# Raw own rows as residual: ScalarE writes the normalised rows, and x is not loaded a second time

## The chip, the cores and the metric

The kernel runs on all 8 cores of one Trainium2 chip as one program. Each core computes half of the query rows of one of the four batches, and no core waits for another. A time is the device time in microseconds (us) of the slowest core. The two runs of the kernel before took 681.0 and 716.34 us, so their median is 698.67 us.

## The reference

```python
xn = layernorm(x)                                # (4, 1024, 1024), eps 1e-5
s  = attention(xn, wq, wk, wv, wo)               # 32 heads of 32, 8 key/value heads, rope, causal
# g: a block on the same xn
x_norm  = layernorm(xn) * in_gamma + in_beta
thought = x_norm[:, -1] @ agg_w + agg_b          # one row for each batch
for _ in range(4):
    t = layernorm(thought) * pn_gamma + pn_beta
    t = gelu(t @ d1_w + d1_b)
    thought = thought + t @ d2_w + d2_b
broadcast = thought @ bc_w + bc_b
gate = sigmoid(xn @ gate_w + gate_b)
g = silu(layernorm(xn + gate * broadcast) * out_gamma + out_beta)
out = x + s * g                                  # x is the raw input
```

Two forms of the same rows of x are needed at the end: the normalised ones inside the last layer norm, and the raw ones in the last addition.

## The kernel before

A core owns 512 rows of queries (`OWN`), held as `NQ` = 4 tiles of 128 rows by 1024 columns. Its work is a list of slots (`SLOTS`, lines 67 to 79). Every engine walks the same list in order and does, slot by slot, what the tables name for it, so the place of an instruction in an engine's queue is fixed by its slot and by the order of the `if` blocks inside the engine's loop. The slots are: `x` (load and normalise x, turn it), `k`, `q`, `v` (projections), `g` (gate), `s` (scores, exponentials and values, 8 groups of 20), `tail`, `o` (the output projection, 4 column chunks by 4 row tiles, with `o7` between chunk 0 and chunk 1) and `end`. Matrix products on float32 data are made from high and low parts, three matmuls for each 128-deep block.

Beside this a serial chain of one row runs (`thought`): matmuls with one column (line 1129) against weights that stream through `ring`, four places of 1 MB. A planner (`place_chain`, lines 163 to 199) sets these pieces into the slots by fixed costs. Its last piece, `bc`, falls into slot 222, which is ("o", 0, 3); it adds the broadcast row into the tile `bcast` (VectorE, line 944). `_bc` is this slot's number. The last slots are then:

- 222 ("o", 0, 3): ScalarE makes the high part of group 7's result (L785) and the fourth sigmoid (L788); VectorE takes statistics of own tile 0 before `bc`, and adds the two halves of `bcast` after.
- 223 ("o7"): TensorE makes four short products, ScalarE copies them out of PSUM into `s_sb` (L792, four copies; here, too, ("o", 1, i) waits on TensorE for the copy of tile i, line 1247). VectorE takes statistics of own tile 1 and normalises it. SyncE issues the second load of x (L550).
- 224 ("o", 1, 0): ScalarE rounds weight chunk W_O+2 to its high part (`high`, L706), VectorE then makes its low part (`low`, L842). SyncE issues the load of chunk W_O+3 only behind that `low`.
- 225, 227, 229, 231: `Z_AT`, the four tiles of the last layer norm on VectorE (L1008 to L1015), with a small power on GpSimd (L604) and the gate times the broadcast of the next tiles there (L618). 226: `high` and `low` of W_O+3.
- 228, 230, 232, 234: `SILU_AT`, the SiLU on ScalarE (L797). From 230 on, `MOST_AT` (GpSimd, L680 and L682, 768 columns) and `REST_AT` (VectorE, L888 and L889, 256 columns; for tile 3 all columns) multiply by s and add x; SyncE stores each tile (L556).

The own rows come in four tiles `xs`, in the order 2, 3, 0, 1 (`XS_ORDER`), loaded around the last `s` slots (L529, L534). In the slots of `XS_AT` (204, 208, 222, 223) VectorE takes their statistics (L822 to L826), waits for GpSimd's power (L604) and writes the normalised rows over the raw ones (L998). The raw rows are loaded again into `x_again`, a tile of 2 MB over the first two places of `ring`, after the last use of the ring. In the `x` slots the same normalisation is done in another way: GpSimd makes the power (L575) and minus mean times rstd (`nmx`, L578), and ScalarE applies both in one activation (L726).

Of the kernel before, what the change touches and what calls it, by code (L numbers as in the profile page):

```python
# [10 lines left out]
ALU = mybir.AluOpType  # L11
# [3 lines left out]
P = 128  # L15
# [193 lines left out]
_bc = next(s for s, c in enumerate(CHAIN) if ("bc", 1) in c[0] + c[1])  # L209
AGAIN_AT = _bc + 1  # L210
PREP[max(_bc + 1, SLOTS.index(("o", 1, 2)))] = W_O + 3
# [65 lines left out]
def build_kernel(nc, x, x_last, chain_w, main_w, cols, d1_b, gate_b, bc_b, out_g, out_b, rope, masks, pick, out):  # L277
# [3 lines left out]
    with ExitStack() as ctx:  # L281
# [55 lines left out]
        xs = [at(f"xs{i}", RAW_AT + i * D, [P, D])[:] for i in range(2)] + [at("xs2", K_AT, [P, D])[:], at("xs3", KS2_AT, [P, D])[:]]  # L337
        x_again = at("x_again", RING_AT, [P, NQ, D])[:]

# [51 lines left out]
        bc_in, bc_done, vec_in = sem("bc_in"), sem("bc_done"), sem("vec_in")  # L391
        xs_in, xa_in = [sem(f"xs_in{i}") for i in range(NQ)], sem("x_again_in")
        o_done, s_done = sem("o_done"), sem("s_copied")
# [29 lines left out]
        def _(sp):  # L423
# [47 lines left out]
            for s, slot in enumerate(SLOTS):  # L471
# [67 lines left out]
                if slot == ("o", 0, 1):  # L539
# [6 lines left out]
                    load_w(W_O + 2)  # L546
                if s == AGAIN_AT:

                    sp.wait_ge(ring_used, NB)
                    sp.dma_start(x_again, x.rearrange("(i p s) d -> p i s d", p=P, s=SHARE)[:, :, 0, :]  # L550
                                 ).then_inc(xa_in, 16)
                if s in REST_AT:
# [7 lines left out]
        def _(pool):  # L560
# [41 lines left out]
            def tile_rstd(n):  # L602
                pool.wait_ge(ev_done, n + 1)
                nc.gpsimd.tensor_tensor(rstd[:], ve[:], mhalf[:], ALU.pow).then_inc(er_done, 1)  # L604

            def y_norm(g):
# [20 lines left out]
            for s, slot in enumerate(SLOTS):  # L627
# [34 lines left out]
                if s in XS_AT:  # L662
                    tile_rstd(XS_ORDER.index(XS_AT[s]))
                if s in Z_AT:

                    i = Z_AT[s]
                    if i == 0:
                        pool.wait_ge(bc_done, 2)
                        pool.wait_ge(gs_done, NQ)
                        gate_bcast(1)  # L670
                    tile_rstd(NQ + i)
                    if 0 < i + 2 < NQ:
                        gate_bcast(i + 2)
                if MOST_AT.get(s, NQ) < NQ - 1:
                    i = MOST_AT[s]
                    pool.wait_ge(silu_done, i + 1)
                    pool.wait_ge(s_done, NQ * (D // CW - 2) + i + 1)
                    pool.wait_ge(xa_in, 16)
                    A = gate[:, i, 0:MOST]
                    nc.gpsimd.tensor_tensor(A, A, s_sb[i][:, 0:MOST], ALU.mult).then_inc(prod_done, 1)  # L680
                    pool.wait_ge(prod_done, i + 1)
                    nc.gpsimd.tensor_tensor(A, A, x_again[:, i, 0:MOST], ALU.add).then_inc(most_done, 1)  # L682
        @block.scalar
        def _(act):
# [47 lines left out]
            for s, slot in enumerate(SLOTS):  # L732
# [56 lines left out]
                if kind == "o7" or (kind == "o" and slot[1]):  # L789
                    for c, i in ([(0, i) for i in range(NQ)] if kind == "o7" else [slot[1:]]):  # L790
                        act.wait_ge(o_done, c * NQ + i + 1)
                        nc.scalar.activation(s_sb[i][:, c * CW:(c + 1) * CW], pb[i][:, 0:CW], ACT.Copy  # L792
                                             ).then_inc(s_done, 1)
                if s in SILU_AT:
                    i = SILU_AT[s]
                    act.wait_ge(z_done, i + 1)
                    nc.scalar.activation(gate[:, i, :], gate[:, i, :], ACT.Silu).then_inc(silu_done, 1)  # L797
# [13 lines left out]
        def _(dve):  # L811
# [70 lines left out]
            def with_s(i, part, c):  # L882
# [3 lines left out]
                dve.wait_ge(silu_done, i + 1)  # L886
                dve.wait_ge(xa_in, 16)
                link(nc.vector.tensor_tensor(A, A, s_sb[i][:, part], ALU.mult))  # L888
                link(nc.vector.tensor_tensor(A, A, x_again[:, i, part], ALU.add))  # L889

# [61 lines left out]
            for s, slot in enumerate(SLOTS):  # L952
# [40 lines left out]
                if s in XS_AT:  # L993
                    i = XS_AT[s]
                    dve.wait_ge(xs_in[i], 16)
                    statistics(xs[i], mv[:], ve[:], EPS_X, ev_done)
                    dve.wait_ge(er_done, XS_ORDER.index(i) + 1)
                    nc.vector.tensor_scalar(xs[i], xs[i], mv[:, 0:1], rstd[:], ALU.subtract, ALU.mult  # L998
                                            ).then_inc(xs_done, 1)
                if s in Z_AT:  # L1000
# [3 lines left out]
                    if i == 0:  # L1004
                        dve.wait_ge(vec_in, 32)
                        dve.wait_ge(xs_done, NQ)
                        dve.wait_ge(gs_done, NQ)
                        link(nc.vector.tensor_tensor(A, A, bcast, ALU.mult))  # L1008
                    else:
                        dve.wait_ge(gm_done, i)  # L1010
                    link(nc.vector.tensor_tensor(A, A, xs[i], ALU.add))
                    statistics(A, mv[:], ve[:], EPS_F, ev_done)
                    link(nc.vector.scalar_tensor_tensor(A, A, mv[:, 0:1], outg, ALU.subtract, ALU.mult))
                    dve.wait_ge(er_done, NQ + i + 1)
                    nc.vector.scalar_tensor_tensor(A, A, rstd[:], outb, ALU.mult, ALU.add).then_inc(z_done, 1)  # L1015
# [328 lines left out]
```

## Time and profile before

| what | value |
|---|---|
| runs | 681.0 and 716.34 us, median 698.67 us |
| the profiled execution | 681.21 us; its span on the slowest core (5) 679.4 us |
| spans of the 8 cores | 668.1 to 679.4 us |
| busy share of the span | TensorE 86%, VectorE 45%, GpSimd 32%, ScalarE 28% |
| chain that ended last | TensorE 63%, DMA 14%, VectorE 11% |
| second load of x (`x_again`) | 2,048 KB, 8.9 us from issue to landing |

The span runs from the first to the last instruction of core 5; the rest of the 681.21 us lies around it. "Busy" is the time in which an instruction of the engine ran. All stretches below are of core 5 and are counted from the span's start.

### The profile page before, as it was taken

Reading aid. Unit: us, or ns where it says so; the run is one execution under the profiler, and the core shown is the slowest. Engines: PE = TensorE matmul, PEld = TensorE weight load, DVE = VectorE, ACT = ScalarE, POOL = GpSimd, SP = SyncE. Lnnn points to the kernel's source line nnn. Section 1 sums busy time; section 2 is a strip of 40 time slices with the busy share of each in tenths; the row PEclk is TensorE's granted clock in tenths of the full one; section 3 lists DMA queues with packets and bytes.
Section 4 is the critical chain, followed back from the end, with each engine's and each line's share of the span. In section 5 each row is a group of like instructions: output and inputs, shape, how many; then the busy total and the mean of one; then the engine's idle time right before and its main releaser. Section 6 shows DMA issues by size and latency. Waiting matters only on the chain.

```text
span 679.4 us, 9180 instructions; the slowest of 8 cores (668.1 to 679.4 us)
## 1 busy us (share of the span) xinstructions
PE 586.2 (86%) x3597; PEld 306.3 (45%) x3597; DVE 302.7 (45%) x606; ACT 190.1 (28%) x303; POOL 218.9 (32%) x143
## 2 busy tenths in 40 slices
PE   3697999999999999987898989999889986599960
PEld 2564343443377777752342434233333331157960
DVE  5661303213030244312657555465665601355997
ACT  4440202021021111012342434344233453253310
POOL 3401101011010000010635546284727392643354
PEclk9999899989989999996998979799698979599995
DMA  8999999967979999989774999899299969995103
GB/s 238 311 336 337 300 331 269 287 209 226 281 190 301 274 308 347 310 250 294 271 233 139 315 318 305 239 319 325 81 306 341 334 232 284 310 327 230 63 1 124
DMA packets 30747, 178.22 MB, mean 262 GB/s; under 512 B 4080, under 2 KB 4976, under 8 KB 11760
## 3 DMA queue, kind: packets, MB, share of 16 engines
q1 hardware_dynamic: 30448, 177.56, 83.1%
q8 instruction: 29, 0.48, 0.3%
q14 instruction: 14, 0.11, 0.0%
q10 hardware_dynamic: 256, 0.07, 0.0%
HBM read 169.16 MB, written 8.39 MB: 261 GB/s over the span
## 4 chain that ended last, share of the span: by engine, by line
PE 63%; DMA 14%; DVE 11%; issue 5%; POOL 3%; ACT 2%; SPq 0%; DVEq 0%; ACTq 0%; POOLq 0%
PE pb L1033 26%; PE cp L1129 18%; DMA ring<-in_chain_w 10%; PE pa L1047 6%; PE pb L1091 5%; PE pb L1058 4%; DMA raw<-in_main_w 3%; PE tp L1140 2%; DVE junk L872 1%; DVE mxa L879 1%; DMA kept<-in_x 1%; PE pb L1072 1%; POOL rstd L604 1%; DMA qs<-mt 1%; PE pb L1094 1%
## 5 line engine op out<-in xcount | busy, mean ns | idle before, releaser
L766 ACT ACTIVATE pr<-pb 128x512 f32<-128x512 f32 (+1 forms) x160 | 86.0, 555 | 164.6 <-PE pb L1091 94.5
L1033 PE MATMUL pb<-xt,hl 128*128 128x512 f32 x288 | 119.9, 573 | 0.6 <-DVE xt L836 0.6
L593 POOL TENSOR_TENSOR acc<-acc,pr 128x1536 f32<-128x1536 f32 (+5 forms) x48 | 102.4, 2134 | 16.0 <-ACT pr L766 12.7
L872 DVE CUSTOM_DVE_ANT_0 junk<-pa,mask_q 128x256 bf16<-128x256 f32 (+1 forms) x128 | 67.1, 555 | 83.2 <-PE pa L1047 77.2
L1129 PE MATMUL cp<-ring,t_in 128*1 128x512 f32 x576 | 79.5, 626 | 11.2 <-DMA ring<-in_chain_w 6.8
L1033 PEld LDWEIGHTS pb<-xt,hl 128*128 128x128 f32 x288 | 57.4, 209 | 62.5 <-issue 57.9
L1033 PEld LDWEIGHTS pb<-hl,xt 128*128 128x128 f32 x576 | 73.2, 198 | 26.7 <-issue 22.1
L1033 PE MATMUL pb<-hl,xt 128*128 128x256 f32 x576 | 79.6, 292 | 2.1 <-DVE rt L858 1.7
L1091 PE MATMUL pb<-qs,ks 97*128 97x512 f32 (+1 forms) x160 | 74.1, 476 | 7.3 <-DMA qs<-mt 5.7
L1047 PE MATMUL pa<-ks,qs 96*128 96x512 f32 (+1 forms) x192 | 71.7, 421 | 6.9 <-DVE mxa L872 3.8
L1129 PE MATMUL cp<-ring,h_in 128*1 128x512 f32 x416 | 60.8, 663 | 14.2 <-DMA ring<-in_chain_w 14.2
L1091 PEld LDWEIGHTS pb<-qs,ks 97*128 97x128 f32 x160 | 32.1, 205 | 79.4 <-issue 52.2
L641 POOL TENSOR_TENSOR r<-rt,r 128x1024 fp32r<-128x1024 f32 x6 | 14.4, 2400 | 141.3 <-ACT r L751 141.3
L870 DVE TENSOR_REDUCE mxa<-pa 128x1 f32<-128x512 f32 x64 | 42.7, 687 | 19.8 <-PE pa L1047 18.6
L1033 PEld LDWEIGHTS pb<-hl_o,yt 128*128 128x128 f32 x384 | 46.5, 192 | 4.0 <-issue 3.9
L1033 PE MATMUL pb<-hl_o,yt 128*128 128x256 f32 x384 | 48.1, 286 | 0.0
L1058 PE MATMUL pb<-pr,v_sb 128*32 128x64 f32 (+7 forms) x512 | 47.4, 446 | 0.2 <-ACT pr L766 0.2
L1047 PEld LDWEIGHTS pa<-ks,qs 96*128 96x128 f32 x192 | 36.0, 206 | 25.7 <-DVE mxa L872 11.3
L858 DVE TENSOR_TENSOR rt<-pb,cs 128x512 f32<-128x512 f32 x24 | 14.9, 684 | 63.9 <-PE pb L1033 63.9
L716 ACT ACTIVATE fsb<-cp 128x512 f32<-128x512 f32 x22 | 13.1, 597 | 93.1 <-PE cp L1129 93.1
L992 DVE RECIPROCAL rinv<-rinv 128x128 f32<-128x128 f32 x32 | 28.1, 919 | 24.0 <-ACT rinv L781 24.0
L588 POOL COPY acc<-pr 128x256 f32<-128x256 f32 x8 | 3.2, 402 | 90.1 <-ACT pr L766 90.1
(113 smaller groups left out, 525.3 us busy)
## 6 DMA issues: line engine op xcount, KB each, us to landing
ring<-in_chain_w SPq DMA_DIRECT2D x124, 1024.0 KB, 9.2
raw<-in_main_w SPq DMA_DIRECT2D x10, 1024.0 KB, 11.8
qs<-q_scratch SPq DMA_DIRECT2D x24, 256.0 KB, 9.5
kept<-in_x SPq DMA_DIRECT2D x8, 512.0 KB, 6.9
q_scratch<-r SPq DMA_DIRECT2D x8, 512.0 KB, 13.6
raw_o<-in_main_w SPq DMA_DIRECT2D x4, 1024.0 KB, 11.8
kept<-in_chain_w SPq DMA_DIRECT2D x3, 1024.0 KB, 14.0
k_scratch<-r SPq DMA_DIRECT2D x4, 512.0 KB, 15.7
```

What stands on the lines that cost most here:

```text
L593: nc.gpsimd.tensor_tensor(acc[:, :, SUB * j:OWN], acc[:, :, SUB * j:OWN], piece(j), ALU.add).then_inc(add_done, 1)
L641: nc.gpsimd.tensor_tensor(r2, rt[:, 0:2, :], f32(r1), ALU.subtract).then_inc(r2_done, 1)
L766: nc.scalar.activation(piece(j)[:, :, c0:c0 + w], st[n % len(st)][:, 0:REP * w] .rearrange("p (h t) -> p h t", h=REP), ACT.Exp, scale=SCAL ...
L858: last = nc.vector.tensor_tensor(rt[:, o, :], banks[e], table[c], ALU.mult)
L870: last = nc.vector.tensor_reduce(top, at_, AX.X, ALU.max)
L872: last = nc.vector.tensor_tensor_reduce(out=junk[:, k % 2, n * w:(n + 1) * w], in0=at_, in1=mask_q[:, 512 - w:512], scale=1.0, scalar=3 * ...
L992: nc.vector.reciprocal(part, part).then_inc(rv_done, 1)
L1033: last = nc.tensor.matmul(bank, lhs[a](k), rhs[c](k), start=(k, a, c) == (0, 0, 0), stop=(k, a, c) == (KT - 1, 1, 0))
L1047: last = nc.tensor.matmul(pa[k % 2][:, m * w:(m + 1) * w], qs[g % 3][0:QR, h, i * P:(i + 1) * P], ks[g % 3][0:QR, k0:k0 + w], start=True, ...
L1058: last = nc.tensor.matmul(yp[h * HD:(h + 1) * HD, q0:OWN], v_sb[:, j, g * HD:(g + 1) * HD], p[:, h, :], start=(j == 0), stop=(j == NJ - 1))
L1091: last = nc.tensor.matmul(bank, ks[g % 3][:, j * P:(j + 1) * P], qs[g % 3][:, :, q0:q0 + w], start=True, stop=not diag)
L1129: last = nc.tensor.matmul(cp[r:r + 1, :], lhs(kh * PARTS + part), place[:, kh, nb * 512:(nb + 1) * 512], start=start, stop=stop)
```

## The change

Own rows stay raw in `xs`. VectorE only takes their statistics, and keeps them for each tile in `mvx` and `vex`. GpSimd makes the power and `nmx` for each tile, two small instructions in place of one. ScalarE writes the normalised rows into a tile of their own (`xn_own`, in the place that `x_again` had), tile i in slot `_bc` + i, that is in slots 222 to 225. Each of these waits until the ring is used up and until all four tiles' `nmx` are there (`xr_done` at `NJ + NQ`). The layer norm reads `xn_own`, the last additions read `xs`, and the second load of x is gone with its wait on SyncE.

```diff
--- before.py
+++ after.py
@@ -207,7 +207,7 @@
 
 
 _bc = next(s for s, c in enumerate(CHAIN) if ("bc", 1) in c[0] + c[1])
-AGAIN_AT = _bc + 1
+XN_AT = {_bc + i: i for i in range(NQ)}
 PREP[max(_bc + 1, SLOTS.index(("o", 1, 2)))] = W_O + 3
 Z_AT = {max(_bc + 1, SLOTS.index(("o", 1, 1))) + 2 * i: i for i in range(NQ)}
 SILU_AT = {s + 3: i for s, i in Z_AT.items()}
@@ -335,7 +335,7 @@
         s_sb = [at(f"s{i}", X_AT + 4 * KT * CW + i * D, [P, D])[:] for i in range(2)]
         s_sb += [v_sb[:].rearrange("p j c -> p (j c)")[:, i * D:(i + 1) * D] for i in range(2)]
         xs = [at(f"xs{i}", RAW_AT + i * D, [P, D])[:] for i in range(2)] + [at("xs2", K_AT, [P, D])[:], at("xs3", KS2_AT, [P, D])[:]]
-        x_again = at("x_again", RING_AT, [P, NQ, D])[:]
+        xn_own = at("x_again", RING_AT, [P, NQ, D])[:]
 
         ident, ident16 = sb("ident", [P, P]), sb("ident16", [P, P], BF16)
         mask_q, mask_k = sb("mask_q", [P, 512], BF16), sb("mask_k", [P, SUB], BF16)
@@ -389,7 +389,7 @@
         ln_sum, lv_done, lr_done, t_done = sem("ln_sum"), sem("ln_var"), sem("ln_rstd"), sem("t_done")
         hp_done, h_done = sem("h_sum"), sem("h_done")
         bc_in, bc_done, vec_in = sem("bc_in"), sem("bc_done"), sem("vec_in")
-        xs_in, xa_in = [sem(f"xs_in{i}") for i in range(NQ)], sem("x_again_in")
+        xs_in, xo_done = [sem(f"xs_in{i}") for i in range(NQ)], sem("own_var")
         o_done, s_done = sem("o_done"), sem("s_copied")
         xs_done, ev_done, er_done, z_done, silu_done, prod_done, most_done, a_done = (
             sem(f"o_{n}") for n in ("x_norm", "var", "rstd", "z", "silu", "prod", "most", "sum"))
@@ -544,11 +544,6 @@
 
                     wait_low(sp, W_O)
                     load_w(W_O + 2)
-                if s == AGAIN_AT:
-
-                    sp.wait_ge(ring_used, NB)
-                    sp.dma_start(x_again, x.rearrange("(i p s) d -> p i s d", p=P, s=SHARE)[:, :, 0, :]
-                                 ).then_inc(xa_in, 16)
                 if s in REST_AT:
 
                     i = REST_AT[s]
@@ -602,6 +597,14 @@
             def tile_rstd(n):
                 pool.wait_ge(ev_done, n + 1)
                 nc.gpsimd.tensor_tensor(rstd[:], ve[:], mhalf[:], ALU.pow).then_inc(er_done, 1)
+
+            def own_rstd(i):
+                n = XS_ORDER.index(i)
+                pool.wait_ge(xo_done, n + 1)
+                nc.gpsimd.tensor_tensor(rsx[:, i:i + 1], vex[:, i:i + 1], mhalf[:], ALU.pow).then_inc(xp_done, 1)
+                pool.wait_ge(xp_done, NJ + n + 1)
+                nc.gpsimd.tensor_scalar(nmx[:, i:i + 1], mvx[:, i, 0:1], rsx[:, i:i + 1], -1.0, ALU.mult, ALU.mult
+                                        ).then_inc(xr_done, 1)
 
             def y_norm(g):
 
@@ -660,7 +663,7 @@
                 if s in LOW_AT:
                     y_low(LOW_AT[s])
                 if s in XS_AT:
-                    tile_rstd(XS_ORDER.index(XS_AT[s]))
+                    own_rstd(XS_AT[s])
                 if s in Z_AT:
 
                     i = Z_AT[s]
@@ -668,18 +671,18 @@
                         pool.wait_ge(bc_done, 2)
                         pool.wait_ge(gs_done, NQ)
                         gate_bcast(1)
-                    tile_rstd(NQ + i)
+                    tile_rstd(i)
                     if 0 < i + 2 < NQ:
                         gate_bcast(i + 2)
                 if MOST_AT.get(s, NQ) < NQ - 1:
                     i = MOST_AT[s]
                     pool.wait_ge(silu_done, i + 1)
                     pool.wait_ge(s_done, NQ * (D // CW - 2) + i + 1)
-                    pool.wait_ge(xa_in, 16)
+                    pool.wait_ge(xs_in[i], 16)
                     A = gate[:, i, 0:MOST]
                     nc.gpsimd.tensor_tensor(A, A, s_sb[i][:, 0:MOST], ALU.mult).then_inc(prod_done, 1)
                     pool.wait_ge(prod_done, i + 1)
-                    nc.gpsimd.tensor_tensor(A, A, x_again[:, i, 0:MOST], ALU.add).then_inc(most_done, 1)
+                    nc.gpsimd.tensor_tensor(A, A, xs[i][:, 0:MOST], ALU.add).then_inc(most_done, 1)
         @block.scalar
         def _(act):
             def high(w):
@@ -791,6 +794,13 @@
                         act.wait_ge(o_done, c * NQ + i + 1)
                         nc.scalar.activation(s_sb[i][:, c * CW:(c + 1) * CW], pb[i][:, 0:CW], ACT.Copy
                                              ).then_inc(s_done, 1)
+                if s in XN_AT:
+
+                    i = XN_AT[s]
+                    act.wait_ge(ring_used, NB)
+                    act.wait_ge(xr_done, NJ + NQ)
+                    nc.scalar.activation(xn_own[:, i, :], xs[i], ACT.Identity, bias=nmx[:, i:i + 1],
+                                         scale=rsx[:, i:i + 1]).then_inc(xs_done, 1)
                 if s in SILU_AT:
                     i = SILU_AT[s]
                     act.wait_ge(z_done, i + 1)
@@ -884,9 +894,9 @@
                 A = gate[:, i, part]
                 dve.wait_ge(s_done, NQ * c + i + 1)
                 dve.wait_ge(silu_done, i + 1)
-                dve.wait_ge(xa_in, 16)
+                dve.wait_ge(xs_in[i], 16)
                 link(nc.vector.tensor_tensor(A, A, s_sb[i][:, part], ALU.mult))
-                link(nc.vector.tensor_tensor(A, A, x_again[:, i, part], ALU.add))
+                link(nc.vector.tensor_tensor(A, A, xs[i][:, part], ALU.add))
 
             def chain(s, half):
                 for a in CHAIN[s][half]:
@@ -993,25 +1003,22 @@
                 if s in XS_AT:
                     i = XS_AT[s]
                     dve.wait_ge(xs_in[i], 16)
-                    statistics(xs[i], mv[:], ve[:], EPS_X, ev_done)
-                    dve.wait_ge(er_done, XS_ORDER.index(i) + 1)
-                    nc.vector.tensor_scalar(xs[i], xs[i], mv[:, 0:1], rstd[:], ALU.subtract, ALU.mult
-                                            ).then_inc(xs_done, 1)
+                    statistics(xs[i], mvx[:, i, :], vex[:, i:i + 1], EPS_X, xo_done)
                 if s in Z_AT:
 
                     i = Z_AT[s]
                     A = gate[:, i, :]
                     if i == 0:
                         dve.wait_ge(vec_in, 32)
-                        dve.wait_ge(xs_done, NQ)
                         dve.wait_ge(gs_done, NQ)
                         link(nc.vector.tensor_tensor(A, A, bcast, ALU.mult))
                     else:
                         dve.wait_ge(gm_done, i)
-                    link(nc.vector.tensor_tensor(A, A, xs[i], ALU.add))
+                    dve.wait_ge(xs_done, i + 1)
+                    link(nc.vector.tensor_tensor(A, A, xn_own[:, i, :], ALU.add))
                     statistics(A, mv[:], ve[:], EPS_F, ev_done)
                     link(nc.vector.scalar_tensor_tensor(A, A, mv[:, 0:1], outg, ALU.subtract, ALU.mult))
-                    dve.wait_ge(er_done, NQ + i + 1)
+                    dve.wait_ge(er_done, i + 1)
                     nc.vector.scalar_tensor_tensor(A, A, rstd[:], outb, ALU.mult, ALU.add).then_inc(z_done, 1)
                 if MOST_AT.get(s) == NQ - 1:
                     with_s(NQ - 1, slice(0, MOST), D // CW - 2)
```

## Rows read from the trace of the kernel before

**Rows 1.** The page: TensorE's granted clock in 40 slices, in tenths of full speed.
```profile
PEclk9999899989989999996998979799698979599995
```

**Rows 2.** The chain that ended last: start us, duration us, what; 560 to 680.
```profile
563.63 21.43 DMA ring<-in_chain_w
...
617.64 5.67 issue
623.35 0.56 POOL rstd L604
623.93 2.89 DVE xs L998
626.86 2.15 DVE hl_o L842
...
675.67 0.42 DVE gate L889
```

**Rows 3.** Timeline, all engines: start, duration, engine, line, operation [idle before].
```profile
621.44 1.29 DVE L822 BATCH_NORM_STATS2 bst<-xs 128x6 f32<-128x512 f32 x2
...
623.12 0.15 DVE L826 TENSOR_SCALAR ve<-mv 128x1 f32<-128x1 f32 x1
...
623.87 2.40 POOL L618 TENSOR_TENSOR gate<-gate,bcast 128x1024 f32<-128x1024 f32 x1
...
626.74 2.28 DVE L842 TENSOR_TENSOR hl_o<-raw_o,hl_o 128x2048 fp32r<-128x2048 f32 x1
...
655.08 2.68 POOL L682 TENSOR_TENSOR gate<-gate,x_again 128x768 f32<-128x768 f32 x1
...
675.21 0.42 DVE L888 TENSOR_TENSOR gate<-gate,v_sb 128x256 f32<-128x256 f32 x1 [0.27 <-DVE gate L889]
```

**Rows 4.** Timeline of ScalarE, 612 to 680.
```profile
616.17 1.05 ACT L788 ACTIVATE gate<-gate 128x1024 f32<-128x1024 f32 x1
620.96 0.74 ACT L792 ACTIVATE s<-pb 128x256 f32<-128x256 f32 x2 [3.75 <-PE pb L1033]
621.68 0.74 ACT L792 ACTIVATE v_sb<-pb 128x256 f32<-128x256 f32 x2
622.32 1.90 ACT L706 ACTIVATE hl_o<-raw_o 128x2048 fp32r<-128x2048 f32 x1
...
633.81 1.92 ACT L706 ACTIVATE hl_o<-raw_o 128x2048 fp32r<-128x2048 f32 x1 [5.63 <-DMA raw_o<-in_main_w]
```

**Rows 5.** Timeline of the x stage, 0 to 14: one tile's normalisation on ScalarE.
```profile
6.61 0.15 DVE L826 TENSOR_SCALAR vex<-mvx 128x1 f32<-128x1 f32 x1
...
7.50 0.26 POOL L578 TENSOR_SCALAR nmx<-mvx,rsx 128x1 f32<-128x1 f32 x1
7.80 1.24 ACT L726 ACTIVATE kept<-kept,nmx,rsx 128x1024 f32<-128x1024 f32 x1 [5.79 <-POOL nmx L578]
```

**Rows 6.** Groups of ScalarE by form: busy us, mean ns | idle before.
```profile
L726 ACT ACTIVATE kept<-kept,nmx,rsx 128x1024 f32<-128x1024 f32 x8 | 10.0, 1247 | 11.2 <-POOL nmx L578 11.2
...
L726 ACT ACT_TABLE_LOAD x1 | 1.3, 1283 | 0.7 <-PEq L1335 0.7
```

**Rows 7.** Timeline, 560 to 612: a table load and the activation behind it.
```profile
601.68 1.28 ACT L788 ACT_TABLE_LOAD   x1
602.98 1.06 ACT L788 ACTIVATE gate<-gate 128x1024 f32<-128x1024 f32 x1
```

**Rows 8.** The instructions of tile xs: ns min/median/max, first and last start.
```profile
L998 DVE TENSOR_SCALAR xs<-xs,mv,rstd x4: 812/814/2883, 580.9 to 623.9; 128x1024 f32<-128x1024 f32 x4
```

**Rows 9.** Timeline of TensorE, 619 to 665.
```profile
620.00 36.55 PE L1033 MATMUL pb<-hl_o,yt 128*128 128x256 f32 x300
```

**Rows 10.** Busy us of each engine in stretches, then granted clock, DMA share, GB/s.
```profile
585.00:587.00 2.00, 1.90 (x9) 0.19 (x9) 0.00 (x0) 0.00 (x0) 2.00 (x1) 0.50 0.99 324
...
591.00:593.00 2.00, 2.00 (x15) 0.55 (x11) 0.00 (x0) 0.74 (x2) 2.00 (x1) 0.87 1.01 365
...
640.00:656.00 16.00, 16.00 (x135) 16.00 (x135) 14.54 (x15) 1.99 (x4) 8.15 (x5) 1.00 0.00 1
```

## The prediction

> **What bounds the kernel now.** I read four views. The granted clock over the whole span comes first: it falls below full speed again and again [rows 1], so a stall of TensorE can cost more than its own length. The chain that ended last says where the change can matter. Up to 615 us it runs over TensorE and the stream of weights into the ring, with one wait of 21.43 us for a ring load among it [rows 2]; nothing of the change lies on that part. From 623.35 us on it is made of VectorE and GpSimd: the power for own tile 1, the normalisation L998, the low part of chunk W_O+2 (L842), and then, to the last L889 at 675.67 us, the four layer norms and the last additions [rows 2]. TensorE is not on this part. It runs its last 300 matmuls without a break from 620.00 to 656.55 us [rows 9], and the last row tile is multiplied and added at 675.21 us [rows 3]. So the question is what decides when VectorE may start L842 at 626.74 us, since everything after it follows back to back. The timeline of ScalarE tells the other half: four copies from 620.96 us, then the high part of W_O+2 from 622.32 to 624.22 us [rows 4]. ScalarE is ready 2.5 us before VectorE now. From 617.22 us, when the fourth sigmoid ends, it only waits for TensorE's `o7` products.
>
> **Removed.** L998 goes four times: three at about 0.81 us and one at 2.88 us, the last beside GpSimd's 2.40 us L618 [rows 3, 8]. The first two lie in slots 204 and 208, where the chain runs over the ring load and TensorE [rows 2]; they also held VectorE for GpSimd's power. Nothing that TensorE waits for stands behind them there but the reciprocals, so I take 0. The third (slot 222) lies before VectorE's wait for `bc`: 0. The fourth is on the chain: VectorE is free at about 623.3 us in place of 626.74 us. The second load of x goes with its wait on SyncE; its first reader is L682 at 655.08 us, and no wait for a DMA stands with that row [rows 3], so nobody gains. Behind it in SyncE's queue stands only the load of the last vector `outb`, which waits for TensorE's operand anyway: 0.
>
> **Added on GpSimd.** Four `nmx` of 0.26 us [rows 5]. Three are early: GpSimd's next work there waits for ScalarE or VectorE. The fourth is part of the wait below.
>
> **Moved to ScalarE, and the new wait.** Four activations of 1.247 us [rows 6], in slots 222 to 225. The first stands directly behind the fourth sigmoid, which ends at 617.22 us [rows 4], and it waits for the `nmx` of all four tiles. Tile 1 is the last: its statistics start at 621.44 us, after `bc`, and their last instruction starts at 623.12 us [rows 3]. In the x stage the same step began at 6.61 us and the activation at 7.80 us [rows 5], 1.19 us on. So the first activation starts at 623.12 + 1.19 = 624.31 us. Queued behind it on ScalarE, in this order: the four copies of `o7`, the activation for tile 1, and the high part of W_O+2, on which L842 waits.
>
> The sum, from 624.31 us: activation 1.25, copies 622.32 - 620.96 = 1.36, activation 1.25, high part 1.90 [rows 4, 6] make 5.76, so the high part ends at 630.07 us. L842 then starts at about 630.1 us against 626.74 us: **3.4 us later**. Between its statistics and L842 VectorE now idles for some 6.8 us. Afterwards the order is as before: the load of W_O+3 waits for L842's end, so it moves by the same 3.4 us. Its high part at 633.81 us, after 5.63 us of waiting for the load [rows 4], moves to about 637.2 us, and VectorE asks for it only after the first layer norm. The activations for tiles 2 and 3 fill ScalarE's gaps before that. The layer norms each find their input ready. So the end moves by 3.4 us and nothing is given back: span 679.4 + 3.4 = 682.8 us, time 681.21 + 3.4 = 684.6 us.
>
> **TensorE.** Product ("o", 1, 0) waits for the first copy. It could follow at about 621.4 us; now the copy ends at 624.31 + 1.25 + 0.37 = 625.9 us. That is a stall of about 4.6 us. After the wait for a ring load that ended at 585.06 us [rows 2] the granted clock stood at 0.50 (1.2 GHz) and was back at full speed for most of the stretch from 591 us, some 6 us later [rows 10]. At half speed for 6 us it loses 3 us more. The matmuls then end at 656.55 + 4.6 + 3 = 664.2 us, against the last use of their result at 675.21 + 3.4 = 678.6 us [rows 3, 9]. This cost lies beside VectorE's work: 0 on the end. The cover is 14 us.
>
> **Unknown prices.** The activation has not been seen in this place. Below it is bounded by L998's 0.81 us on VectorE, above by 1.25 us with a table load of 1.28 us before each [rows 6, 7, 8]; I take 1.25 us, the same form on the same engine. With 0.81 us the shift is 2.5 us; with one table load on the chain ahead of the next function it is 4.7 us, with two 6.0 us. In the x stage the identity and the copies took turns with one load [rows 6], and a load ahead of the first activation would fall into ScalarE's wait after 617.22 us, hence none in the sum. The Trainium skill (ScalarE: Activation LUTs, "Table sets: the hidden batching unit") says that identity is in every set, which the x stage bears out for one set; no row shows it behind the sigmoid. The same page ("What ACT_TABLE_LOAD costs") puts a switch at 1.28 us and a drain of 1.38 us behind it; two switches would then make the shift 3.4 + 5.3 = 8.7 us, an estimate from that page. Here the load from 601.68 us is followed by its activation at 602.98 us, 0.02 us after it [rows 7]; the trace has no such drain, and the measurement decides.
>
> **Rivals.**
> - *The gain of VectorE carries through.* L842 would start when both the statistics (623.3 us) and an undelayed high part (624.22 us) are there: at 624.3 in place of 626.74 us, -2.5 us, 678.7 us. It needs ScalarE's new activations not to hold the copies and the high part. For it: L998 at 2.88 us stands on the chain. Against it: the order within the slots. The Trainium skill (SBUF — State Buffer, "SBUF: two separate sides") says that GpSimd and VectorE take a shared port in turn for whole instructions; L998's 2.88 us beside L618 against 0.81 us alone agrees [rows 3, 8]. By that rule L998 leaving would give 2.9 us back, if ScalarE were not next in line. Chance 0.08.
> - *TensorE becomes the bound: slower by over 2%.* The stall before ("o", 1, 0) drops the clock, and it stays down through the output projection. A matmul takes 36.55 / 300 = 0.122 us at full clock [rows 9, 10]; 288 of them at twice that take 70.2 us from 626.0 us, to 696.2 us. A copy (0.37), two VectorE instructions (0.9) and the store with the end (679.4 - 676.1 = 3.3) follow: span 700.8 us, time 702.6 us, +3.1%. It decides from (678.2 - 626.0) / 288 = 0.181 us a matmul. For it: the clock does fall [rows 1, 10]. Against it: it was back about 6 us after that long wait, and the output projection is denser. Chance 0.04.
> - *Nothing to be seen.* The ring loads of the stages before (one wait alone is 21.43 us [rows 2]) fall otherwise by a few us, or the change's 3.4 us are partly covered: 679 to 682 us. Chance 0.13.
> - My forecast, 682 to 688 us (2.5 to 6.0 us of shift, with a us for the loads): 0.75.
>
> **How the numbers follow.** The time is 684.6 us, against the profiled execution's 681.21 us; that agrees with the lower of the two runs shown, 681.0 us. The other run took 716.34 us, 5% more for the same program, and the median of 698.67 us lies between them. A median that again takes in one such run would lie near 698.67 + 3.4 = 702 us. That, and the second rival at 703 us, set the upper end at 703 us; the first rival sets the lower end at 678 us. About 2% is what a measurement of this kernel can tell from no change. Like against like, only TensorE's rival or several mishaps at once reach it on the slow side (0.06), and nothing named reaches it on the fast side (0.03); 0.91 remains.
>
> **What would show it.** In the changed kernel ScalarE should idle from the fourth sigmoid (L788) for about 7 us until GpSimd's `nmx` of tile 1, then run one identity activation of 1.25 us, four copies, another, and the high part of W_O+2. L842 for that chunk should have ScalarE's high part as its releaser, after some 6 to 7 us of idle time on VectorE. TensorE should wait some 4.6 us before ("o", 1, 0) and end 5 to 8 us later than now, still over 10 us ahead of the last addition. From L842's start to the end the distance should be as before, 679.4 - 626.74 = 52.7 us. Wrong would be the forecast if VectorE starts L842 straight after the statistics, if a table load stands between the activations and the copies, if the clock after the stall stays at 0.50 beyond 640 us, or if the distance from L842 to the end shrinks.

## The result and the profile after

The changed kernel took 685.14 us (median of 32 runs, 679.64 to 701.37), the kernel before 681.44 us (median of 31 runs, 677.21 to 716.34). The ratio is 1.0046, with a 95% interval of 1.0029 to 1.0062: slower by 0.5%, about 3.1 us. That is clear of 1, and far below 2%. The ratio leaves out disturbed executions, such as the 716.34 us; that run alone had put the median of the two runs shown ahead of the prediction at 698.67 us.

The profiled execution after has a span of 681.1 us on core 3 (the eight cores: 665.5 to 681.1 us). Spans of single cores differ by several us, and they do so ahead of the last 61 us, so two spans say little about 3 us. The end of the kernel can be measured better. I take as the starting point the start of ScalarE's last copy of the row sums (`fsb`): 615.15 us on core 5 before, 613.89 us on core 3 after, and anywhere from 603.70 to 615.15 us on the eight cores before. From there to the end of VectorE's last addition it is 60.92 to 60.97 us on all eight cores before, and 63.87 to 63.91 us on all eight after. I call it the **distance** below. It grew by 2.95 us, and that is the whole effect (2.95 / 681.4 = 0.43%).

The timeline of all engines after, core 3, in the stretch that decides (lines of the changed code: L802 writes the normalised rows, L795 are the `o7` copies, L709 the high part, L852 the low part, L621 GpSimd's product of gate and broadcast; the tile `xn_own` stands in the rows under the name `x_again`):

```profile
614.91 1.05 ACT L791 ACTIVATE gate<-gate 128x1024 f32<-128x1024 f32 x1
...
620.18 1.29 DVE L832 BATCH_NORM_STATS2 bst<-xs 128x6 f32<-128x512 f32 x2
...
621.85 0.15 DVE L836 TENSOR_SCALAR vex<-mvx 128x1 f32<-128x1 f32 x1
622.09 0.55 POOL L604 TENSOR_TENSOR rsx<-vex,mhalf 128x1 f32<-128x1 f32 x1 [5.70 <-DVE vex L836]
622.73 0.26 POOL L606 TENSOR_SCALAR nmx<-mvx,rsx 128x1 f32<-128x1 f32 x1
622.96 2.35 POOL L621 TENSOR_TENSOR gate<-gate,bcast 128x1024 f32<-128x1024 f32 x1
623.09 1.24 ACT L802 ACTIVATE x_again<-xs,nmx,rsx 128x1024 f32<-128x1024 f32 x1 [7.14 <-POOL nmx L606]
624.24 0.64 ACT L795 ACTIVATE s<-pb 128x256 f32<-128x256 f32 x2
624.75 36.83 PE L1040 MATMUL pb<-hl_o,yt 128*128 128x256 f32 x288 [4.02 <-ACT s L795]
624.77 0.66 ACT L795 ACTIVATE v_sb<-pb 128x256 f32<-128x256 f32 x2
625.29 1.25 ACT L802 ACTIVATE x_again<-xs,nmx,rsx 128x1024 f32<-128x1024 f32 x1
626.43 1.92 ACT L709 ACTIVATE hl_o<-raw_o 128x2048 fp32r<-128x2048 f32 x1
628.38 2.29 DVE L852 TENSOR_TENSOR hl_o<-raw_o,hl_o 128x2048 fp32r<-128x2048 f32 x1 [6.37 <-ACT hl_o L709]
...
635.58 1.92 ACT L709 ACTIVATE hl_o<-raw_o 128x2048 fp32r<-128x2048 f32 x1 [2.01 <-DMA raw_o<-in_main_w]
...
676.89 0.42 DVE L898 TENSOR_TENSOR gate<-gate,v_sb 128x256 f32<-128x256 f32 x1 [0.27 <-DVE gate L899]
677.35 0.42 DVE L899 TENSOR_TENSOR gate<-gate,xs 128x256 f32<-128x256 f32 x1
```

Read it as one queue. ScalarE finishes the fourth sigmoid at 615.96 us and stands for 7.14 us at the first write of normalised rows, which waits for GpSimd's `nmx` of tile 1. The `o7` products are done meanwhile, but their copies stand behind that write. TensorE waits 4.02 us for the first copy, VectorE 6.37 us for the high part. VectorE's statistics of tile 1 end at 622.00 us, and nothing of its own work is left before L852. From the start of those statistics to the low part it is 8.20 us; before it was 626.74 - 621.44 = 5.30 us [rows 3]. From the start of the low part to the end of the last addition it is 49.39 us on this core; before, 49.35 us [rows 2, 3]. So all but 0.04 us of it happened in the 8.20 us.

The chain that ended last, after, shows the same from behind: before, this place held GpSimd's power, L998 and L842 [rows 2].

```profile
622.73 0.28 POOL nmx L606
623.04 0.05 issue
623.09 0.16 ACT x_again L802
...
624.24 0.64 ACT s L795 x2
624.88 0.55 ACT v_sb L795 x2
625.42 1.13 ACT x_again L802
626.55 1.81 ACT hl_o L709
```

TensorE's granted clock in stretches after (core 3; busy us of TensorE, its weight load, VectorE, ScalarE and GpSimd, then clock, DMA share, GB/s):

```profile
620.00:624.00 4.00, 0.72 (x7) 0.52 (x5) 1.68 (x5) 0.91 (x1) 1.82 (x3) 1.00 0.00 0
624.00:628.00 4.00, 3.25 (x16) 3.29 (x17) 0.00 (x0) 4.00 (x7) 1.30 (x1) 0.57 0.00 0
628.00:632.00 4.00, 4.00 (x36) 4.00 (x35) 3.59 (x3) 1.86 (x3) 0.00 (x0) 1.00 0.11 12
632.00:640.00 8.00, 8.00 (x65) 8.00 (x64) 7.28 (x8) 4.09 (x5) 3.88 (x2) 0.88 0.31 127
```

After the stall the clock stood at 0.57 over 4 us, near its lower level of 1.2 GHz, and over the next 4 us at 1.00, its upper level of 2.4 GHz. It fell once more, to 0.88 over the 8 us behind that. The last matmul ends at 661.58 us, 15 us ahead of the last use at 676.89 us.

### The profile page after: what moved, and what is told of

The parts are those of the page before. It is cut to its first block, busy times and chain, and to the rows that moved or that the text cites. A ratio compares the mean times of both kernels' runs of the same rounds, so it can differ in the third digit from the quotient of the medians.

```text
span 681.1 us, 9191 instructions; the slowest of 8 cores (665.5 to 681.1 us)
## 1 busy us (share of the span) xinstructions
PE 591.9 (87%) x3597; PEld 308.9 (45%) x3597; DVE 297.3 (44%) x602; ACT 194.7 (29%) x307; POOL 219.9 (32%) x147
## 4 chain that ended last, share of the span: by engine, by line
PE 67%; DMA 12%; DVE 10%; issue 5%; POOL 2%; ACT 2%; SPq 0%; DVEq 0%; ACTq 0%; POOLq 0%
PE pb L1040 28%; PE cp L1136 18%; DMA ring<-in_chain_w 9%; PE pa L1054 6%; PE pb L1098 5%; PE pb L1065 4%; PE tp L1147 2%; DMA kept<-in_x 2%; DVE junk L882 1%; DVE mxa L889 1%; PE pb L1079 1%; DVE bst L832 1%; DMA qs<-mt 1%; PE pb L1101 1%; POOL rstd L599 1%
## 5 line engine op out<-in xcount | busy, mean ns | idle before, releaser
L1040 PEld LDWEIGHTS pb<-hl,xt 128*128 128x128 f32 x576 | 71.7, 194 | 26.7 <-issue 22.1
L1040 PE MATMUL pb<-hl,xt 128*128 128x256 f32 x576 | 78.1, 288 | 2.1 <-DVE rt L868 1.7
L1040 PE MATMUL pb<-hl_o,yt 128*128 128x256 f32 x384 | 50.4, 293 | 4.0 <-ACT s L795 4.0
L1040 PEld LDWEIGHTS pb<-hl_o,yt 128*128 128x128 f32 x384 | 48.6, 200 | 8.2 <-issue 8.1
L1054 PEld LDWEIGHTS pa<-ks,qs 96*128 96x128 f32 x192 | 36.7, 211 | 26.8 <-DVE mxa L882 12.8
L754 ACT ACTIVATE r<-rt 128x1024 fp32r<-128x1024 f32 x6 | 6.3, 1058 | 92.3 <-DVE rt L872 67.9
```

The source lines that it names most:

```text
L1040: last = nc.tensor.matmul(bank, lhs[a](k), rhs[c](k), start=(k, a, c) == (0, 0, 0), stop=(k, a, c) == (KT - 1, 1, 0))
L1054: last = nc.tensor.matmul(pa[k % 2][:, m * w:(m + 1) * w], qs[g % 3][0:QR, h, i * P:(i + 1) * P], ks[g % 3][0:QR, k0:k0 + w], start=True, ...
```

## The experiments

Theory A is the prediction's: ScalarE's queue carries the wait for the four `nmx` over to the copies and the high part. Rival B puts the cost on TensorE's stall and clock, rival C on anything in the change but its order; rival D gives the second load a price of its own. Low parts and distances are from the profiled executions, the ratios from 12 executions or more; the distance spreads by some 0.1 us over the eight cores of every kernel but e9_before_early. "Low part" is the start of W_O+2's low part from the starting point, with its duration.

| kernel | low part, us | distance, us | ratio to before, 95% interval |
|---|---|---|---|
| before | 11.6, takes 2.28 | 60.93 | 1 |
| changed | 14.5, takes 2.29 | 63.88 | 1.0046 (1.0029 to 1.0062) |
| e1_late | 9.1, takes 4.54 | 60.70 | 0.9984 (0.9964 to 1.0004) |
| e2_no_second_load | 11.6 | 60.88 | 0.9992 (0.9963 to 1.0021) |
| e3_twice | 16.7 | 66.14 | 1.0078 (1.0047 to 1.0108) |
| e4_own_wait | 12.3 | 61.65 | 1.0003 (0.9982 to 1.0023) |
| e6_stall_only | 11.5, takes 2.28 | 60.96 | 1.0016 (0.9993 to 1.0039) |
| e8_early_statistics | 9.1, takes 2.29 | 58.52 | 0.9962 (0.9941 to 0.9984) |
| e9_before_early | 9.4, takes 2.29 | 58.79 (median core) | 0.9958 (0.9934 to 0.9982) |
| e7_first_norm_first | 17.9, takes 2.28, behind the first layer norm | 57.45 | 0.9968 (0.9946 to 0.9989) |

**The writes two slots later.**

```diff
-XN_AT = {_bc + i: i for i in range(NQ)}
+XN_AT = {_bc + 2 + i: i for i in range(NQ)}
```

> The changed kernel with ScalarE's four writes of normalised rows two slots later (224 to 227), so that the four o7 copies and the high part of W_O+2 stand ahead of them in ScalarE's queue; all else stays, GpSimd's second small instruction too. Theory A (the new activations hold up the high part of W_O+2, and through it VectorE): the high part is back at 0.9 us after the first write would have been free, VectorE starts W_O+2's low part 2.9 us after the start of tile 1's statistics (before: 5.3, changed: 8.2), the end comes 2.4 us earlier than before and 5.3 us earlier than changed: ratio to before 0.9965, about 679.0 us. Rival B (TensorE's stall of 4 us and its clock cost the time): the stall is gone, so the time of before, 1.000. Rival C (the cost lies in the separate tile, GpSimd's extra instruction or the raw rows, not in the order): stays at 1.0046.

The low part did start at 9.1 us, and TensorE's stall was gone, but the distance is 60.70 us: the cost of the change disappears, and of the 2.4 us to be gained on top 0.23 us arrived. Rival C falls. The timeline (core 0) shows what took the rest:

```profile
624.57 2.41 POOL L621 TENSOR_TENSOR gate<-gate,bcast 128x1024 f32<-128x1024 f32 x1
624.59 4.54 DVE L852 TENSOR_TENSOR hl_o<-raw_o,hl_o 128x2048 fp32r<-128x2048 f32 x1 [0.97 <-ACT hl_o L709]
625.25 0.38 ACT L795 ACTIVATE s<-pb 128x256 f32<-128x256 f32 x1 [0.69 <-PE pb L1040]
625.53 1.24 ACT L802 ACTIVATE x_again<-xs,nmx,rsx 128x1024 f32<-128x1024 f32 x1
```

The low part started 0.02 us after GpSimd's product and took 4.54 us in place of 2.28 us, 2.26 us more. Before, the same product had run beside L998, which took 2.88 us for 0.81 us of work [rows 3, 8]. VectorE pays some 2 us for running beside the product. This toll did not leave with L998: it passed to the next instruction of VectorE. In the changed kernel the product fell into VectorE's idle time, and L852 takes 2.29 us there. My first rival's sum, 2.5 us gained, counted the toll as part of L998, and was wrong in that. The Trainium skill (SBUF — State Buffer, "SBUF: two separate sides") describes a port that VectorE, with two inputs in SBUF, and GpSimd take in turn for a whole instruction; by that rule the later one waits some 2.4 us, and the trace agrees (2.26 us).

**The kernel before without the second load** (the residual added is the normalised x).

```diff
-                if s == AGAIN_AT:
-                    sp.wait_ge(ring_used, NB)
-                    sp.dma_start(x_again, ...).then_inc(xa_in, 16)
...
-                    pool.wait_ge(xa_in, 16)
+                    pool.wait_ge(xs_done, NQ)
...
-                    nc.gpsimd.tensor_tensor(A, A, x_again[:, i, 0:MOST], ALU.add).then_inc(most_done, 1)
+                    nc.gpsimd.tensor_tensor(A, A, xs[i][:, 0:MOST], ALU.add).then_inc(most_done, 1)
...
```

VectorE's last additions change in the same way.

> The kernel before with the second load of x and its waits left out, and nothing else: the last additions read the normalised rows in xs (so the residual added is the normalised x, not the raw one). Theory A: nobody waited for that load and nothing is queued behind it that wants to go earlier, so 1.000 (within 0.001) and the same distances in the last 60 us. Rival D (the 2 MB compete with the load of W_O+2 and of the last vectors, and reading another place is of account): faster by 1 to 2 us, 0.9975 to 0.9985.

The distance is 60.88 us against 60.93 us: 0.05 us for 2 MB. The last vector, `outb`, landed 3.5 to 4.9 us after its issue on the eight cores, where it had taken 7.6 to 10.5 us, and nobody was waiting for it. The cover was thin, though: before, it landed 10.1 to 13.0 us after the starting point, and VectorE asked for it at 13.8 us. The interval of the ratio is too wide to part 1.000 from rival D's 0.9985, so the verdict rests on the distance.

**The first two writes done twice.**

```diff
                     act.wait_ge(xr_done, NJ + NQ)
+                    if i < 2:
+                        nc.scalar.activation(kept[:, i, 0, :], xs[i], ACT.Identity, bias=..., scale=...)
```

> The changed kernel with ScalarE's activations for tiles 0 and 1 each done twice (the extra ones write to a place that nobody reads). Theory A: both extra activations stand on the path to the high part of W_O+2, 1.14 us each as they start behind one another, so VectorE's low part starts 10.5 us after the start of tile 1's statistics in place of 8.2, and the time is 2.3 us above the changed kernel: ratio to before 1.008. Rival B (TensorE's stall): only the first extra one lengthens the stall, +1.15 us, ratio 1.0063. Rival C: 1.0046 as changed.

The distance grew from 63.88 to 66.14 us, 2.26 us for two activations, 1.13 us each. Rival B's 1.15 us for both together and rival C's nothing are out by the distance; the interval of the ratio still holds rival B's 1.0063. TensorE's last matmul moved too, to 48.4 to 51.3 us after the starting point (before: 41.4 to 42.1), with no sign of it in the distance.

**Each write behind its own nmx.**

```diff
-                    act.wait_ge(xr_done, NJ + NQ)
+                    act.wait_ge(xr_done, NJ + XS_ORDER.index(i) + 1)
```

> The changed kernel with each write of normalised rows waiting only for its own tile's nmx, slots as changed. Tile 0's write can then run in ScalarE's idle time behind the fourth sigmoid; TensorE's stall goes; tile 1's write still stands ahead of the high part of W_O+2 and waits for tile 1's nmx. Theory A: the high part starts 4.05 us after the start of tile 1's statistics, VectorE's low part at 6.0 us (before 5.3, changed 8.2): +0.7 us against before, ratio 1.001. Rival B: 1.000, with TensorE running through from its o7 products on. Rival C: 1.0046.

From the starting point (618.81 us on core 5), tile 0's write started at 2.0 us, right behind the fourth sigmoid, the copies at 5.8 us as before, and TensorE ran through. Tile 1's write at 9.2 us still kept the high part until 10.35 us:

```profile
628.02 1.24 ACT L802 ACTIVATE x_again<-xs,nmx,rsx 128x1024 f32<-128x1024 f32 x1 [1.94 <-POOL nmx L606]
629.17 1.90 ACT L709 ACTIVATE hl_o<-raw_o 128x2048 fp32r<-128x2048 f32 x1
...
631.10 2.29 DVE L852 TENSOR_TENSOR hl_o<-raw_o,hl_o 128x2048 fp32r<-128x2048 f32 x1 [4.17 <-ACT hl_o L709]
631.23 1.23 ACT L802 ACTIVATE x_again<-xs,nmx,rsx 128x1024 f32<-128x1024 f32 x1
```

The low part comes at 12.28 us, +0.7 us, and the distance is 61.65 us, +0.72 us. This is what parts A from B in the trace: no stall of TensorE, and still a cost of the size that A gave. The ratio alone can't tell 1.001 from 1.000.

**TensorE's stall alone.**

```diff
-                if s in PREP:
+                if s in PREP and PREP[s] != W_O + 2:
                     high(PREP[s])
+                if kind == "o7":
+                    high(W_O + 2)
+                    for n in range(2):
+                        nc.scalar.activation(kept[:, n, 1, :], kept[:, n, 0, :], ACT.Copy)
```

> The kernel before with TensorE's stall alone: ScalarE makes the high part of W_O+2 ahead of the four o7 copies (slot 223), with two extra copies of 1,024 columns between them that nobody reads. TensorE then waits some 3.5 to 4 us before (o, 1, 0), as in the changed kernel, while the high part of W_O+2 is ready earlier than before and VectorE stays bound by its own normalisation. Theory A (the stall has 14 us of cover): the distance from the last copy of the row sums to the end stays at 60.93 us, ratio 1.000. Rival B (the stall and the clock after it are what the change costs): +3 us, 63.9 us, ratio 1.0044.

TensorE waited (core 5) and the clock fell, and the distance is 60.96 us against 60.93 us: the stall costs nothing.

```profile
629.01 2.83 DVE L1002 TENSOR_SCALAR xs<-xs,mv,rstd 128x1024 f32<-128x1024 f32 x1 [0.66 <-POOL rstd L604]
630.88 0.64 ACT L796 ACTIVATE s<-pb 128x256 f32<-128x256 f32 x2
...
631.76 2.28 DVE L846 TENSOR_TENSOR hl_o<-raw_o,hl_o 128x2048 fp32r<-128x2048 f32 x1
```

```profile
631.38 37.47 PE L1037 MATMUL pb<-hl_o,yt 128*128 128x256 f32 x288 [4.31 <-ACT s L796]
```

```profile
633.00:637.00 4.00, 4.00 (x21) 4.00 (x20) 3.93 (x4) 0.12 (x1) 0.00 (x0) 0.50 0.43 135
```

The first fence is the timeline, the second that of TensorE, the third a stretch with the granted clock at 0.50. The high part had long been made here, and still the low part waits for the normalisation to end at 631.84 us: VectorE was the one that bound the kernel before. The measured ratio is 1.0016, with 1 inside its interval and rival B's 1.0044 outside it. Rival B falls.

**Statistics one slot earlier.**

```diff
-         SLOTS.index(("o", 0, 3)): XS_ORDER[2], SLOTS.index(("o7",)): XS_ORDER[3]}
+         SLOTS.index(("o", 0, 2)): XS_ORDER[2], SLOTS.index(("o", 0, 3)): XS_ORDER[3]}
...
-XN_AT = {_bc + i: i for i in range(NQ)}
+XN_AT = {_bc: [0, 1, 2], _bc + 3: [3]}
...
-                    act.wait_ge(xr_done, NJ + NQ)
+                    act.wait_ge(xr_done, NJ + XS_ORDER.index(i) + 1)
...
```

> The changed kernel with VectorE's statistics of own tiles 0 and 1 one slot earlier (221 and 222, ahead of the last step of the chain of one row), and ScalarE's writes where ScalarE idles: tiles 0, 1 and 2 in slot 222, tile 3 in slot 225, each behind its own nmx. GpSimd's product of gate and broadcast for tile 1 can then run from the moment the broadcast is there, while VectorE waits for the high part. Theory A2 (the run with the late writes gained only 0.24 us because VectorE's low part, 2.29 us alone, took 4.54 us beside GpSimd's 2.41 us product): the low part starts at 9.1 us after the last copy of the row sums and takes 2.3 us, the distance to the end is 58.5 us in place of 60.93 (before), ratio 0.9965. Rival E (the long low part came from ScalarE's writes or TensorE's reads beside it): it stays at 4.5 us, the distance at 60.7 us.

The timeline (core 4): GpSimd's product runs while VectorE idles, and the low part takes its own 2.29 us. TensorE runs all through it, as in the run with the late writes. ScalarE is less busy beside it here (0.38 us of 2.29 us, against 2.51 us of 4.54 us there), so this run alone does not clear ScalarE's writes. The run with each write behind its own nmx does: there the low part takes 2.29 us with a write at 631.23 us right beside it, ScalarE and TensorE busy all the time, and only GpSimd idle. Rival E falls.

```profile
616.44 3.49 ACT L801 ACTIVATE x_again<-xs,nmx,rsx 128x1024 f32<-128x1024 f32 x3
...
620.75 2.42 POOL L622 TENSOR_TENSOR gate<-gate,bcast 128x1024 f32<-128x1024 f32 x1 [3.78 <-DVEq L955]
...
621.63 1.90 ACT L710 ACTIVATE hl_o<-raw_o 128x2048 fp32r<-128x2048 f32 x1
623.56 2.29 DVE L851 TENSOR_TENSOR hl_o<-raw_o,hl_o 128x2048 fp32r<-128x2048 f32 x1 [2.95 <-ACT hl_o L710]
```

The distance is 58.52 us, as forecast. This version beats both kernels: its ratio to before is 0.9962, that is 0.4% faster (0.2 to 0.6% by the interval).

**The same shift in the kernel before,** with VectorE's normalisation and the second load in place; the diff is the first two lines of the one above.

> The kernel before with nothing but the same shift of own tiles 0 and 1 one slot earlier (statistics, GpSimd's power and VectorE's normalisation in slots 221 and 222); the second load stays. Theory A2: tile 1's normalisation takes 0.8 us in an idle time of VectorE, GpSimd's product runs beside nothing, the low part starts at 9.1 us: 58.5 us to the end, ratio 0.9965, the same as with ScalarE's writes. Rival F (taking the normalisation from VectorE is of worth by itself): 0.5 us or more behind the run with the writes on ScalarE.

The distance is 58.79 us on the median core, 0.27 us more than with the writes on ScalarE, so the forecast of the same 58.5 us missed by that, and less than the 0.5 us that rival F asked for. The one slot gives the gain, 2.14 us of distance; who writes the normalised rows gives 0.3 us. These arise where tile 1 is normalised (core 1): L998 takes 1.76 us beside GpSimd's low part of the last group, so VectorE comes to the first half of the broadcast 3.85 us after the starting point, against 3.54 us in the run with the writes on ScalarE.

```profile
615.10 0.55 POOL L604 TENSOR_TENSOR rstd<-ve,mhalf 128x1 f32<-128x1 f32 x1 [2.67 <-DVE ve L826]
615.62 1.28 POOL L615 TENSOR_TENSOR yt<-yc,yt 128x512 fp32r<-128x512 f32 x1
615.68 1.76 DVE L998 TENSOR_SCALAR xs<-xs,mv,rstd 128x1024 f32<-128x1024 f32 x1 [0.66 <-POOL rstd L604]
...
617.36 0.68 DVE L944 TENSOR_TENSOR bcast<-tp,bcast 128x512 f32<-128x512 f32 x1
```

Six cores have 58.77 to 58.91 us, but core 5 has 59.32 us and core 7 has 60.04 us. The trace of core 7 shows why:

```profile
609.85 0.38 SPq L550 DMA_DIRECT2D x_again<-in_x  x1
...
613.25 0.33 SPq L538 DMA_DIRECT2D outb<-in_out_b  x1
...
622.71 1.23 DVE L1008 TENSOR_TENSOR gate<-gate,bcast 128x1024 f32<-128x1024 f32 x1 [1.18 <-DMA outb<-in_out_b]
```

The first layer norm now asks for `outb` at 11.6 us after the starting point, 2.2 us earlier than before. With the second load ahead of it `outb` lands at 10.4 to 12.8 us, and VectorE waits 1.18 us for it on core 7, 0.43 us on core 5, 0.03 us on core 2. In the run with early statistics, which has no second load, it landed at 5.9 to 8.4 us and no core waited. So once the work is moved up, the second load does have a price on some cores, up to 1.2 us. This version without the second load and with VectorE's normalisation was not run.

**The first layer norm ahead of the low part,** on top of the early statistics.

```diff
-Z_AT = {max(_bc + 1, SLOTS.index(("o", 1, 1))) + 2 * i: i for i in range(NQ)}
+Z_AT = {_bc + 1 + 2 * i: i for i in range(NQ)}
...
-                        dve.wait_ge(vec_in, 32)
+                        dve.wait_ge(vec_in, 16)
...
+                    dve.wait_ge(outb_in, 16)
...
```

The added wait stands right ahead of the first use of `outb`.

> As the run with early statistics, and the layer norms start one slot pair earlier: the first one stands before the low part of W_O+2 (slots 223, 225, 227, 229), with a wait of its own for the last vector. VectorE has no idle time then between the broadcast and the last layer norm. Theory A2: the first layer norm starts at 6.2 us after the last copy of the row sums, but runs into GpSimd's product for tile 1 (+2.3 us); the low part ends at 20.2 us against 23.1 for the same work before: 2.9 us gained, 58.0 us to the end, ratio 0.9958. TensorE waits some 2 us for the low part before (o, 2, 0), covered. Rival B: that stall shows, and the gain is 1 us or less.

By the distance, 57.45 us, it is the shortest, 1.07 us under the run with early statistics and 0.5 us better than forecast; where those 0.5 us come from is not shown. TensorE waited 1.85 us for the low part, and the gain on the kernel before is still 3.48 us of distance, so rival B's 1 us or less is out. The toll was paid where it was expected (core 4):

```profile
624.04 2.42 POOL L622 TENSOR_TENSOR gate<-gate,bcast 128x1024 f32<-128x1024 f32 x1 [3.78 <-DVEq L955]
624.12 3.42 DVE L1013 TENSOR_TENSOR gate<-gate,bcast 128x1024 f32<-128x1024 f32 x1 [0.22 <-DVE bcast L953]
```

The measured ratios don't show that last 1 us: 0.9968 (0.9946 to 0.9989) against 0.9962 (0.9941 to 0.9984). Which of the two is faster stays open.

## Why the prediction was right or wrong

- **Where the change is decided: right.** VectorE's start of the low part of W_O+2 bound the kernel before (the stall-only run), and the new wait on ScalarE took its place. The releaser is the one named, the idle time of VectorE was 6.37 us (forecast 6 to 7), ScalarE's 7.14 us (about 7).
- **The size of the shift: too large by a sixth.** Forecast 3.4 us, measured 2.90 us at the low part and 2.95 us at the end. The term that was mis-sized is the queue from the first write to the end of the high part: 5.76 us in the sum, 628.35 - 623.09 = 5.26 us in the trace. The four copies took 1.05 us, not 1.36 us, because their products were all ready; the 1.36 us before were TensorE's pace. The two activations take 1.25 us each but start their follower after 1.15 and 1.14 us. The step from the last statistics instruction to the first write was 1.24 us against the 1.19 us taken from the x stage.
- **The second load, GpSimd's extra instruction, the early slots: nothing, right for this change.** Removing the load is worth 0.05 us of distance. The reason given was too simple: `outb` stood behind the load and landed as little as 0.8 us ahead of its use, a cover that the run with the shift in the kernel before spent.
- **TensorE: right in kind.** A stall of 4.02 us against 4.6 us forecast, a clock near its lower level for a few us, and an end 15 us ahead of its use. The stall's end was right to 0.1 us; its start was set 0.6 us too early, as the `o7` products run for 1.98 us, longer than until the first copy is made. The last matmul ends 5.5 to 7.4 us later from the starting point than before on the eight cores, 7.6 us was the sum.
- **How the numbers follow: this step failed.** It let 698.67 us, the median of two runs 5% apart, stand as the time before. Against that, 684.6 us reads as 14 us or 2% faster, while the sum itself argued 3.4 us or 0.5% slower. I had seen that the profiled execution agrees with the lower run, and should have taken 681 us as the time before. In place of that I kept the other run in the range, and carried the upper end to 703 us for it. The runs showed 681.44 us before (median of 31) and a ratio of 1.0046, so the time rose by about 3.1 us. That 684.6 us lies only 0.5 us from the measured median is in part luck: the shift was 0.5 us too large, and single executions of one kernel differ by several us.
- **Table loads: right.** No load stands ahead of the writes or between them and the copies; the only later one is that of the SiLU, as before.
- **My first rival, "the gain of VectorE carries through": wrong in size, also under its own condition.** With ScalarE out of the way 0.23 us came and not 2.5 us, as GpSimd's product met the next instruction of VectorE. I had read that toll in L998's 2.88 us and booked it to L998, when it belongs to the product.

## What to carry to other kernels

A wait put into an in-order queue holds everything behind it: before an operation moves to an idle engine, list what stands behind it there, and when its last input comes. An instruction that is long only beside another engine's does not take its length with it when it goes; look for what the other engine meets next. Idle time of some 3 us ahead of a serial step can be filled by moving ready work in front of it, here by one slot, with no change of engine at all; then look again at the loads that nobody waited for, because an earlier use spends their cover. And a median of two runs that lie 5% apart is no time to set a forecast against: take the run that the profile agrees with.

## What the runs showed of the hardware that was not expected

The last 60 us of this kernel are the same to 0.1 us on all eight cores of nearly every profile, while whole executions differ by 1%; a distance inside the trace can tell 0.3 us, where the ratio of 12 executions to 35 leaves an interval of 0.4 to 0.6% in width, some 3 to 4 us. GpSimd's product of 2.4 us costs the VectorE instruction that starts just behind it 2.1 to 2.3 us, in each of three cases: 0.81 to 2.88 us for a tensor-scalar, 2.28 to 4.54 us and 1.21 to 3.42 us for tensor-tensor.
